# Moving the MLP weight's interpolation taps and roundings to other places of an attention-and-MLP kernel

### Which function is being tuned?

```
# x: (16, 512, 32, 32)
x = x + conv(ln_c(x))                    # ln_c: layer norm over the 512 channels
t = to_tokens(x)                         # (16, 1024, 512)
t = t + ffn(ln_t(t))                     # ln_t: the same norm, eps 1e-5

conv: q, k, v = split(w_qkv @ x)         # 8 heads of 64
      k = softmax(k, over tokens); q = softmax(q, over the head's 64)
      out = w_proj @ ((q v^T) k) + b_proj
ffn:  ll, lh, hl, hh = haar_dwt2(x)      # over token pairs and channel pairs
      ll_up = interp_linear_last(ll, 512)
      h = gelu(ll_up @ fc1_w.T + fc1_b)  # 2048 hidden
      ll_new = h @ fc2_w.T + fc2_b
      return haar_idwt2(ll_new, lh, hl, hh)
```

### Which lines change?

Five of the eight gathers stood in image 1's chunks (`TAP_SLOT`). Now gather 0 stands among image 0's K tiles, gather 1 inside its last K tile's low part, gathers 2 and 3 among its residuals, gather 4 at chunk 0 of image 1, gather 5 in image 1's last K tile, gather 6 among its residuals, and unit 7's taps one at a time in MLP steps 1, 3 and 4. The rounding of w1 is done by quarters (`w1_high`), two ahead of the MLP and two in its steps 3 and 8; the second half of w2 is rounded in step 1 and subtracted in step 7. In image 0's token norm ScalarE makes `sum_hi` from `total`, where GpSimd added the pair a second time. Two K maxima are taken ahead of Newton steps and the low band. The gains of the last norm are split over four MLP steps. The load of w2 goes ahead of unit 7's.

```diff
-TAP_SLOT = (1, 3, 5, 6, 7)
+TAP_STEP = {1: 1, 3: 2, 4: 3}
-MLP_GAIN = (13, 14)
+MLP_GAIN, MLP_GAIN_ROWS = (13, 15), (13, 14, 15, 16)
+MLP_W1_HIGH, MLP_W2_HIGH, MLP_W2_LOW = (3, 8), 1, 7
@@ sync
             for u in range(UNITS):
+                if u == UNITS - 1:
+                    wait(sp, k_full, 1, PAIRS)
+                    sp.dma_start(w2[:, :, :], fc2_dram).then_inc(fc2_in, 16)
                 if u >= 2:
                     sp.wait_ge(tap, (u - 1) * (TAPS - 1))
@@ gpsimd
-            def split_sum(h, k, added, summed):
+            def split_sum(norm, h, added, summed):
+                if norm is t0:
+                    pool.wait_ge(added, 3 * h + 1)
+                    add(total[:, :], pair_sum[:, 0, :], pair_sum[:, 1, :], ALU.add).then_inc(added, 1)
+                    pool.wait_ge(added, 3 * h + 3)
+            def w1_low(q):
+                s = slice(q * QH, q * QH + QH)
+                pool.wait_ge(w1_hi_r, q + 1)
+                add(w1_lo[:, :, s], w1[:, :, s], w1_hi[:, :, s].bitcast(F32), ALU.subtract).then_inc(w1_lo_r, 1)
-            for j in range(2):
+            for j in range(3):
                 k_low(1, j)
-            for q in range(QUARTERS):
+            for q in range(2):
+                w1_low(q)
...
+            w1_low(2)
             pool.wait_ge(t1.squared, 2)
...
+            w1_low(3)
@@ scalar
+            def sum_high(added, h):
+                act.wait_ge(added, 3 * h + 2)
+                copy(sum_hi[:, h, :], total[:, :]).then_inc(added, 1)
+            def w1_high(q):
+                act.wait_ge(tap, (q + 1) * MT * (TAPS - 1))
+                copy(w1_hi[:, :, q * QH:q * QH + QH], w1[:, :, q * QH:q * QH + QH]).then_inc(w1_hi_r, 1)
+            def w2_high(k):
+                act.wait_ge(fc2_in, 16)
+                s = slice(k * G // 2, k * G // 2 + G // 2)
+                copy(w2_hi[:, s, :], w2[:, s, :]).then_inc(w2_hi_r, 1)
+            for u in range(2):
+                first_tap(u)
             k_tile(0, 0)
...
-            for u in (1, 2):
+            for u in range(2, 5):
                 first_tap(u)
             for t in range(CHUNKS):
+                if t == 0:
+                    sum_high(t0.added, 0)
+                if t == 2:
+                    sum_high(t0.added, 1)
+                if t in (4, 6):
+                    sum_high(t0.sq_added, t // 2 - 2)
-                if t in TAP_SLOT:
-                    first_tap(3 + TAP_SLOT.index(t))
+                if t in (5, 7):
+                    first_tap(5 if t == 5 else 6)
...
             k_tile(1, 3)
             k_high(1, 3)
+            w1_high(0)
             ll_high(0)
+            w2_high(0)
+            w1_high(1)
...
                 hidden(i)
+                if i == 0:
+                    first_tap(UNITS - 1)
+                if i == MLP_W2_HIGH:
+                    w2_high(1)
+                if i in MLP_W1_HIGH:
+                    w1_high(2 + MLP_W1_HIGH.index(i))
@@ vector
                 nc.vector.reciprocal(k_inv[:, j:j + 1], k_sum[:, j:j + 1]).then_inc(k_inved.sem, 1)
+                gather(5 if b else 1)
                 wait(dve, ek_hi_r, b, PAIRS)
...
             for j in range(2):
                 k_tile(0, j)
+            gather(0)
+            k_tile(0, 2)
             newton(n1, stat[0], 0, LN_C_EPS, guess_row)
-            k_tile(0, 2)
+            k_gains(0)
             x_scale(0)
-            k_gains(0)
             for p in range(PAIRS):
                 mt_low(0, p)
+            k_tile(0, 3)
             newton(n1, stat[1], 1, LN_C_EPS, guess_row)
-            k_tile(0, 3)
+            last_k_low(0)
             x_scale(1)
-            last_k_low(0)
             x_low(0)
-            gather(0)
...
-            gather(1)
+            gather(2)
             residual(0, 2)
-            gather(2)
+            gather(3)
             residual(0, 3)
@@ image 1's chunks
-                if t in TAP_SLOT:
-                    gather(3 + TAP_SLOT.index(t))
+                if t == 0:
+                    gather(4)
...
+            k_tile(1, 3)
             low_band(t0, 0, 1)
-            k_tile(1, 3)
             last_k_low(1)
...
-            for k in range(2):
-                g = slice(k * G // 2, k * G // 2 + G // 2)
-                dve.wait_ge(w2_hi_r, k + 1)
-                tt(w2_lo[:, g, :], w2[:, g, :], w2_hi[:, g, :].bitcast(F32), ALU.subtract).then_inc(w2_lo_r, 1)
-                residual(1, 2 + k)
+            gather(6)
+            residual(1, 2)
+            w2_low(0)
+            residual(1, 3)
             for i in range(2 * G):
                 hidden_low(i)
+                if i in TAP_STEP:
+                    add_tap(UNITS - 1, TAP_STEP[i])
+                if i == MLP_W2_LOW:
+                    w2_low(1)
```

More of the change, by code:

```diff
@@ L394, in _ @@
                 sp.dma_start(fc1_st[:, u % 2], fc1_dram[:, 2 * m:2 * m + TAPS, n * QH:n * QH + QH]).then_inc(fc1_in[u % 2], 16)
-            wait(sp, k_full, 1, PAIRS)
-            sp.dma_start(w2[:, :, :], fc2_dram).then_inc(fc2_in, 16)
             for b in range(B):
@@ L414, in pair_rows @@
                 add(pair_sum[:, :, :], x[:, 0:2], x[:, 2:4], ALU.add).then_inc(added, 1)
-            def split_sum(h, k, added, summed):
[L418 to L422, removed]
+            def split_sum(norm, h, added, summed):
[3 more added lines that the diff above has]
+                    pool.wait_ge(added, 3 * h + 3)
+                else:
+                    pool.wait_ge(added, 2 * h + 1)
+                    add(total[:, :], pair_sum[:, 0, :], pair_sum[:, 1, :], ALU.add)
+                    add(sum_hi[:, h, :], pair_sum[:, 0, :], pair_sum[:, 1, :], ALU.add).then_inc(added, 1)
+                    pool.wait_ge(added, 2 * h + 2)
+                add(sum_lo[:, h, :], total[:, :], sum_hi[:, h, :].bitcast(F32), ALU.subtract).then_inc(summed, 1)
             def channel_pair(norm, x, h):
@@ L430, in channel_sum @@
                     pool.wait_ge(n1.var, h + 1)
-                split_sum(h, h, norm.added, norm.summed)
+                split_sum(norm, h, norm.added, norm.summed)
             def square_pair(norm, sq, h):
@@ L438, in square_sum @@
                 pool.wait_ge(norm.mean, h + 1)
-                split_sum(h, h, norm.sq_added, norm.sq_summed)
+                split_sum(norm, h, norm.sq_added, norm.sq_summed)
             def k_low(b, j):
@@ L764, in _ @@
             guess(n1, stat[1], 1, eps_c, guess_row, (n1.inv_dev, 1))
-            first_tap(0)
             k_tile(0, 3)
@@ L792, in _ @@
             block_diagonal(1)
-            act.wait_ge(tap, UNITS * (TAPS - 1))
-            for q in range(2):
-                copy(w1_hi[:, :, q * QH:q * QH + QH], w1[:, :, q * QH:q * QH + QH]).then_inc(w1_hi_r, 1)
             k_tile(1, 2)
@@ L800, in _ @@
             guess(t0, stat[1], 1, eps_t, guess_row, (t0.inv_dev, 1))
-            for q in range(2, QUARTERS):
-                copy(w1_hi[:, :, q * QH:q * QH + QH], w1[:, :, q * QH:q * QH + QH]).then_inc(w1_hi_r, 1)
             k_tile(1, 3)
             k_high(1, 3)
+            w1_high(0)
             ll_high(0)
-            act.wait_ge(fc2_in, 16)
-            for k in range(2):
-                s = slice(k * G // 2, k * G // 2 + G // 2)
-                copy(w2_hi[:, s, :], w2[:, s, :]).then_inc(w2_hi_r, 1)
+            w2_high(0)
+            w1_high(1)
             for m in range(MT):
@@ L966, in q_low, with add_tap, w2_low @@
                     ALU.subtract).then_inc(eq_lo_r.sem, 1)
+            def add_tap(u, i):
+                n, m = divmod(u, MT)
+                to = w1[:, m, n * QH:n * QH + QH]
+                if i == 1:
+                    dve.wait_ge(fc1_in[u % 2], 16 * (u // 2) + 16)
+                    dve.wait_ge(tap0, u + 1)
+                else:
+                    dve.wait_ge(tap, u * (TAPS - 1) + i - 1)
+                stt(to, fc1_st[:, u % 2, i, :], coef[:, m, i:i + 1], to, ALU.mult, ALU.add).then_inc(tap, 1)
             def gather(u):
-                n, m = divmod(u, MT)
-                dve.wait_ge(fc1_in[u % 2], 16 * (u // 2) + 16)
-                to = w1[:, m, n * QH:n * QH + QH]
                 for i in range(1, TAPS):
[L974 to L978, removed]
+                    add_tap(u, i)
+            def w2_low(k):
+                g = slice(k * G // 2, k * G // 2 + G // 2)
+                dve.wait_ge(w2_hi_r, k + 1)
+                tt(w2_lo[:, g, :], w2[:, g, :], w2_hi[:, g, :].bitcast(F32), ALU.subtract).then_inc(w2_lo_r, 1)
             def k_gains(b):
@@ L1023, in ll_low, with gain_row, gain_rows, gains @@
                     ALU.subtract).then_inc(ll_lo_r.sem, 1)
-            def gains(b, h):
+            def gain_row(b, h):
                 wait(dve, pair_normed, b, h + 1)
                 nc.vector.tensor_scalar(stat[h], stat[h], -0.5, 1.0, ALU.mult, ALU.add).then_inc(gained.sem, 1)
+            def gain_rows(b, h, k):
                 wait(dve, gained, b, h + 1)
                 wait(dve, paired, b, h + 1)
```

(11 more changed lines are left out.)

### What did one profiled run look like?

One profiled execution on the slowest core, in us unless ns is written; L12 is line 12 of the kernel. 1 busy time (PEld: TensorE's weight loads), 2 busy tenths in 40 slices (PEclk: granted clock), 3 DMA queues, 4 the chain that ended last, 5 costly groups with the idle time before them and its releaser, 6 DMA issues.

```text
span 326.7 us, 3944 instructions; the slowest of 8 cores (324.2 to 326.7 us)
## 1 busy us (share of the span) xinstructions
PE 304.7 (93%) x1484; PEld 199.0 (61%) x1484; DVE 230.9 (71%) x301; ACT 171.1 (52%) x247; POOL 164.2 (50%) x101
## 2 busy tenths in 40 slices
PE   5898999999999999969899697999999999999992
PEld 5764454554547874534444343678888778788871
DVE  0499896996187895898988896879547589632235
ACT  1379766247565501352624259582649969444430
POOL 1014849878970007454547468807604645992000
PEclk9799999999999999997999799999999999999999
DMA  6999600000000057040312000330000000043006
GB/s 151 284 331 311 219 4 1 2 0 0 2 0 0 8 169 211 0 131 2 126 36 95 0 0 3 128 128 2 0 0 0 3 0 0 2 127 129 1 2 257
DMA packets 10259, 23.41 MB, mean 72 GB/s; under 512 B 1024, under 2 KB 3200, under 8 KB 9856
## 3 DMA queue, kind: packets, MB, share of 16 engines
q1 hardware_dynamic: 10240, 23.15, 22.3%
HBM read 18.96 MB, written 4.19 MB: 71 GB/s over the span
## 4 chain that ended last, share of the span: by engine, by line
PE 58%; DVE 23%; ACT 11%; issue 3%; DMA 2%; POOL 1%; DVEq 1%; ACTq 0%
PE ring L97 16%; PE ring L99 16%; PE ring L98 16%; DVE w L978 7%; DMA tokens<-in_x 2%; ACT e_tmp L651 2%; PE norm_bank L1304 2%; PE qv_bank L99 2%; PE qv_bank L97 2%; PE qv_bank L98 2%; DVE centred L887 1%; DVE k_max L930 1%; DVE tokens L909 1%; DVE vn L960 1%; DVE wq_lo L882 1%
## 5 line engine op out<-in xcount | busy, mean ns | idle before, releaser
L97 PE MATMUL ring<-wq_hi,xn_hi 128*128 128x512 f16 x120 | 46.1, 384 | 0.8 <-DVE wq_lo L882 0.5
L99 PE MATMUL ring<-wq_hi,xn_lo 128*128 128x512 f16 x120 | 46.2, 385 | 0.0
L98 PE MATMUL ring<-wq_lo,xn_hi 128*128 128x512 f16 x120 | 46.2, 385 | 0.0
L1039 DVE TENSOR_TENSOR h_lo<-ring,h_hi 128x512 fp32r<-128x512 f32 x32 | 21.8, 689 | 33.3 <-PE qv_bank L99 20.9
L717 ACT ACTIVATE ring<-ring,fc1b 128x512 f32<-128x512 f32 x32 | 21.1, 659 | 34.0 <-PE ring L99 33.8
L448 POOL TENSOR_TENSOR vn_lo<-vn,vn_hi 128x512 f16<-128x512 f32 x16 | 19.4, 1213 | 34.5 <-ACT vn_hi L581 34.5
L666 ACT ACTIVATE ring<-ring,weight_scales 128x512 f32<-128x512 f32 x16 | 10.5, 657 | 44.3 <-DVE ring L946 44.3
L978 DVE SCALAR_TENSOR_TENSOR w<-fc_staged,interp_taps,w 128x512 f32<-128x512 f32 x24 | 29.2, 1216 | 5.9 <-ACT w L581 5.3
L97 PE MATMUL ring<-ek_hi,mt 128*128 128x512 f32 x64 | 25.4, 397 | 0.6 <-DVE ek_lo L999 0.6
L97 PE MATMUL ring<-xn_hi,wq_hi 128*128 128x512 f16 x64 | 24.7, 386 | 0.6 <-ACT e_tmp L651 0.6
L99 PE MATMUL ring<-ek_hi,mt 128*128 128x512 f32 x64 | 24.9, 390 | 0.0
(11 more groups left out here) (211 smaller groups left out, 782.6 us busy)
## 6 DMA issues: line engine op xcount, KB each, us to landing
fc_staged<-in_fc_rows SPq DMA_DIRECT2D x8, 1024.0 KB, 6.0
out_dram<-tokens SPq DMA_DIRECT2D x8, 512.0 KB, 3.3
tokens<-in_x SPq DMA_DIRECT2D x4, 512.0 KB, 12.9
tokens<-in_x SPq DMA_DIRECT2D x1, 2048.0 KB, 19.0
w<-in_fc_t SPq DMA_DIRECT2D x1, 2048.0 KB, 8.5
staged<-in_wqkv_t SPq DMA_DIRECT2D x2, 512.0 KB, 8.7
staged_v<-in_wqkv_t SPq DMA_DIRECT2D x1, 1024.0 KB, 12.4
staged<-in_wqkv_t SPq DMA_DIRECT2D x1, 1024.0 KB, 16.2
```

The lines of the kernel that those rows point to most:

```text
L97: nc.tensor.matmul(out, a_hi, b_hi, start=start, stop=False, skip_group_check=skip)
L98: nc.tensor.matmul(out, a_hi, b_lo, start=False, stop=False, skip_group_check=skip)
L99: return nc.tensor.matmul(out, a_lo, b_hi, start=False, stop=stop, skip_group_check=skip)
L1039: tt(h_lo[:, i % RING, :], hbank[i % RING], h_hi[:, i % RING, :].bitcast(F32), ALU.subtract).then_inc(h_lo_r.sem, 1)
```

### What were the times without the change?

| | |
|---|---|
| measured time | 328.91 us (328.4 to 329.0) |
| profiled execution | 328.52 us, span of its slowest core 326.7 us |
| TensorE (PE) busy | 304.7 us, 93% |
| VectorE (DVE), ScalarE (ACT), GpSimd (POOL) busy | 230.9, 171.1, 164.2 us |
| chain that ended last | PE 58%, DVE 23% (line 978, the taps, 7%), ACT 11% |
| PE waits, 122 to 240 us | 4.0 us for GpSimd's sum_lo (L422), 2.8 for vn_lo (L448), 1.6 for ScalarE's qv copy (L581), 0.6 for ek_lo (L999) |
| DVE idle before chunk 1 of image 1, up to 129.56 us | 3.76 us |
| ScalarE's roundings | a quarter of w1 1.0 us (1.99 for two), half of w2 1.9 us (3.72 for two) |
| DVE in MLP step 7 (249.6 to 251.7 us) | 2.06 us idle, waiting for GpSimd's total |
| ACT from 245.2 to 266.2 us | one idle stretch longer than 0.5 us (0.72) |

### What happened to the run time?

The kernel now needs 2.8% less time.

The changed kernel takes 319.96 us (median of 4 runs, 319.6 to 320.4) against 328.96 us before (328.4 to 329.2): the ratio is 0.9719, with a 95% interval of 0.9699 to 0.9739, 9.0 us less.

A forecast was written before the change was run, and what follows sets the result against it. The prediction took TensorE to set the pace, idling only when other engines, chiefly VectorE with its gathers, came late. Terms: 8.6 + 0.7 + 1.5 - 1.5 - 2.0 = 7.3 us less, so 321.6 us, range 319.6 to 324.6.

The forecast's parts named there:

- The chunks become bound by TensorE: Image 1's chunks: with four of five gathers out, TensorE alone binds; 8.6 us gained, plus 0.7 us for low clock.
- Waits that stay: Attention: 1.5 us taken off the gain for remaining waits, such as the last K tile's low part behind gather(5).
- The 1.5 us behind the chunks: Behind image 1's chunks: about 1.5 us gained, as w1's rounding no longer stands ahead of K's third exponential.
- One GpSimd addition less per sum: Sums in the chunks: each loses a GpSimd addition of 1.3 us, named beside the gathers' removal.
- The MLP gives back 2.0 us: MLP: moved work costs 2.0 us: guess about 1.3 us later, mean perhaps 0.5 us later, 0.2 us for the clock.
- a TensorE wait of 0.6 us: MLP, end of ScalarE's stretch from 245 to 266: TensorE waited 0.6 us for the hidden tile behind the norm's guess.
- The strongest way to a slower kernel: MLP: unit 7's load comes late behind w2's, holding ScalarE and TensorE 9 us; about 330.6 us; chance of slower 0.04.

### Why was the prediction right?

**The main cause.** Four of the five gathers no longer stand among image 1's chunks on VectorE. Each had taken 4.4 to 4.6 us there, after which the query and value work, the sums and, through them, TensorE came late. With the taps alone put back where they were (and the weight loads that go with them), and all else of the change kept, the kernel took 335.9 us instead of 320.0: their place is worth 16 us in the changed kernel. The change as a whole gained only 9.0 us (328.96 to 319.96 us). With the taps back the MLP began 2.5 us later than before the change (first Gelu at 233.81 against 231.32 us), so its other parts cost about that much in the attention when the taps stand there, 1.6 us of it as low clock (4.7 against 3.1 us); why was not traced. And they cost some 5 us in the MLP. The sum is 16.6 - 2.5 - 5.2, or 8.9 us of span.

**The chunks become bound by TensorE: right, and more so than forecast.** The forecast took back 6.6 us of idle time, 2.7 us for the clock, and 1.5 us behind the chunks, less 1.5 us for waits that would stay: 9.3 us. The first hidden tile's Gelu came 14.2 us earlier. Added up over slices of 1 us from 84 to 232 us, TensorE before idled 9.6 us and lost 3.1 us to a clock below 1.00 (busy time times what the clock lacked); after, both are zero up to 217 us. So 12.7 of the 14.2 us are these. The rest, 1.2 to 1.5 us on every core, lies mostly in the seven waits themselves: a matmul of 128x512 lasts 0.38 us, but the next one follows after 0.22 when nothing holds it up, so a wait costs 0.16 us more than its idle time. That makes 1.1 us, an estimate.

**Waits that stay: the term that was mis-sized.** None stayed. The gather inside image 1's last K tile took 2.31 us, beside an idle GpSimd, and ran in part during the wait for the tile's high part, which ScalarE wrote by 199.05 us; the low part began 0.9 us later, and TensorE did not wait for it. TensorE's wait of 0.6 us for that tile's low part went too.

**The 1.5 us behind the chunks: the right size for the wrong reason.** The forecast gave them to w1's rounding, which had stood ahead of K's third exponential. The wait there was 1.6 us, up to 197.88 us, for ScalarE's copy of qv, and before the change that copy came ahead of the rounding:

```profile
197.06 0.77 ACT L581 ACTIVATE qv<-qv_bank 64x256 f32<-64x256 f32 x2
197.85 2.00 ACT L581 ACTIVATE w_hi<-w 128x1024 fp32r<-128x1024 f32 x2
```

With the taps alone put back, and the rounding left at its new place, the same wait of 1.6 us returned. It hung on the taps, and that the term fits is luck.

**One GpSimd addition less per sum: named as a help, but worth nothing that could be measured.** With GpSimd adding the pair twice again the kernel took 320.9 us (ratio to the kernel before 0.9736, 0.9707 to 0.9766, against 0.9719, 0.9699 to 0.9739) and TensorE still had no wait in the chunks. With the taps put back, ScalarE's rounding did not keep those waits away.

**The MLP gives back 2.0 us: the right place, but mis-sized; it was 5.2 us (95.4 to 100.6 us from the first Gelu on).** The forecast had the second subtraction of w2 fall into a VectorE pause of 2.06 us and counted what stood over, with a quarter of w1's rounding on ScalarE. That pause was a wait for GpSimd's total, and the total was itself slowed by the subtraction, from 1.29 to 3.22 us; then GpSimd's subtraction of w1's last quarter slowed VectorE's half sum from 0.69 to 2.72 us. TensorE waited 3.8 us for the variance's sum and then ran at half clock. The forecast had 0.2 us for that clock; in slices of 1 us it is 2.6 us on this core, and 1.6 to 2.5 us on the others. With both subtractions left out the kernel took 314.9 us, the additions 1.29 and 0.69 us, and the wait was gone. The MLP up to TensorE's last matmul then took 89.0 us, where it was 89.3 before and 93.9 to 94.8 with the change, so these two subtractions are the loss. Unit 7's taps are not: with no tap in the MLP the same wait was 3.8 us. All that ScalarE's other new work and the taps leave there is a TensorE wait of 0.2 us for the mean's sum, where the forecast had 0.5.

**A wait read at the wrong place.** The forecast took a TensorE wait of 0.6 us as lying at the end of ScalarE's full stretch, near 266 us, behind the norm's guess. Before the change it lay at 278.56 to 279.12 us, for a hidden tile's low half that VectorE wrote after it had multiplied the tokens by the norm's gains (276.11 to 278.46 us). After the change, which spreads these gains over four steps, it is gone; no run tests that part alone. The link that TensorE came to wait for, the variance's sum, stands ahead of the guess, and before the change TensorE had not waited for it.

**Moving such work within the MLP only moves the price.** With w1's subtraction held back until the half sum was written, the time was 319.9 us and the next small subtraction took 2.28 us. With w2's moved two steps on, the time was 318.5 us, and the subtraction itself took 4.23 us beside GpSimd's channel pairs. With both moved it was 318.4 us.

**The two errors nearly cancel:** 14.2 less 5.2 is 9.0 us, where the forecast had 9.3 less 2.0, or 7.3 us. That the total came within 1.6 us is in part luck.

**The strongest way to a slower kernel did not come.** It had unit 7's load come late behind w2's and hold ScalarE. ScalarE began unit 7's tap at 218.36 us, directly after the first hidden tile, without a wait for its load.

### What carries over to other kernels?

When an engine off the bottleneck has a long, deferrable piece of work in its list, what it costs is what waits behind it: the same gathers cost 16 us among the chunks, while in the pauses of the K tiles and residuals TensorE waited for none of them. Before moving such a piece into a pause, look at what ends the pause: if it is an addition of the neighbour with which the two engines slow each other (here VectorE and GpSimd, in the work on tiles in SBUF), the piece lengthens the pause that was to hide it. Put it where the other of the two has nothing to do, and count the low clock after each long TensorE wait as part of the price.

### What did the runs show of the hardware?

**VectorE and GpSimd hold each other up by whole instructions.** A VectorE addition of 128x512 from SBUF took 0.69 us alone; begun 0.9 us after a GpSimd subtraction (240.27 to 243.35 us), it lasted from 241.18 to 243.90, that is, it ended 0.55 us after GpSimd was through. GpSimd's own total took 3.22 us instead of 1.29 when VectorE's subtraction of w2 ran until 238.67. VectorE's subtractions of hidden tiles, with one input in PSUM, averaged 688 ns over all 32 in the changed kernel, 689 before. The Trainium skill, in "SBUF — State Buffer", section "SBUF: two separate sides", states that a VectorE operation with two SBUF inputs and a GpSimd operation that reads SBUF take the shared port as "an exclusive lock, not a bandwidth split". The traces agree, with 2.72 against 0.69 us and 3.22 against 1.29 us.

**The clock after a wait.** After the wait of 3.8 us the clock was 0.53 of full in 246 to 251 us, so nearly all of it at the lower of the two levels (1.2 GHz, where 2.4 is full), and was 1.00 from 251 us on. With w2's subtraction two steps later the two waits of 1.7 and 1.4 us left the clock at 1.00. So here the wait of 3.8 us cost another 2.6 us (1.6 to 2.5 us on the other cores), and two shorter waits close together cost none. The Trainium skill, in "TensorE: Matmul & The Clock Gate", section "What's actually happening", gives these two levels, 1.2 and 2.4 GHz; the trace agrees, with matmuls of 128x512 following each other at 0.43 us in the slow stretch and 0.23 us outside it.
